# Third layer of a four-layer transformer: gate products between a projection's, a head's values as the stationary side, outputs turned afterwards

## The edit

The values now have no column of ones. A head's 64 values are the stationary side and the 128 columns of `cT` move; two heads write to the upper and lower 64 partitions of one bank. The sums over `cT` are products of their own with ones as the stationary side. Both results come out with positions on the free axis, so ScalarE and VectorE copy them to SBUF and TensorE turns them back (`turn_out`) ahead of the norm. The 16 gate products are dealt out, two behind each of the projection's four products (`project_k` with `beside`). The feed-forward projections of an element run two turns behind its scores instead of one; the loop has one turn more. The feed-forward normalisation moves from VectorE to GpSimd, and the first two layer-norms from GpSimd to VectorE. Of the eight centring products ahead of the loop, three move into its first turn.

```diff
...
+            def f_normalize(b):          # on GpSimd, before on VectorE
...
+            for w_ in range(B + 2):
+                if 0 < w_ <= B:
+                    f_normalize(w_ - 1)
...
+            def sums_out(b):             # on ScalarE
+                act.wait_ge(pv_done, 2 * (b + 1))
+                after(act, out_turned, b)
+                act.copy(numT[:, :, :].rearrange("p c s -> p (c s)"), ps_o[0][:, :]).then_inc(num_kept, 1)
...
+                act.wait_ge(out_turned, b + 1)
+                after(act, total_ready, b)
+                act.activation(square[:, :, :].rearrange("p k d -> p (k d)"), ps_o[1][:, :], ACT.Square).then_inc(square_ready, 1)
...
+            def keep_sums(b):            # on VectorE
+                vector.wait_ge(sums_done, b + 1)
+                after(vector, out_turned, b)
+                for k in range(TPB):
+                    ins = vector.tensor_copy(sumT[:, k * P:(k + 1) * P], ps_q[k][:, S + P:2 * S])
+                ins.then_inc(sums_kept, 1)
...
                 if now:
-                    norms(w_)
+                    keep_sums(w_)
                 if more:
                     maxima(w_ + 1)
+                if now:
+                    norms(w_)
+                if w_ >= 2:
+                    outputs(w_ - 2)
                 if now:
                     scale(w_)
                 if more:
                     tops(w_ + 1)
-                if w_ >= LAG:
-                    outputs(w_ - LAG)
+                if 0 < w_ <= B:
+                    mix(w_ - 1, 1, k_mixed)
+                    mix(w_ - 1, 0, r_mixed)
 
         @block.tensor
...
-            def values(b, n):
-                pe.wait_ge(cT_ready, HEADS * b + n + 1)
-                if n == 0:
-                    after(pe, h_ready, b)
-                at = n * VW
-                for k, c, lo in ((0, 0, 0), (1, 0, P), (1, 1, S)):
-                    ins = pe.matmul(ps_o[k][:, at:at + VW], cT[:, n, lo:lo + P], vaug[:, TPB * b + c, n, :],
-                                    start=c == 0, stop=c == k)
+            def values(b, c):
+                pe.wait_ge(cT_ready, HEADS * b + 2 * (c + 1))
+                after(pe, sums_read, b)
+                for t, to, lo in ((0, 0, 0), (0, P, P), (1, P, S)):
+                    for j in range(2):
+                        n = 2 * c + j
+                        ins = pe.matmul(ps_o[0][DH * j:DH * (j + 1), c * S + to:c * S + to + P], v[:, TPB * b + t, DH * n:DH * (n + 1)],
+                                        cT[:, n, lo:lo + P], start=t == 0, stop=t == (to > 0))
                 ins.then_inc(pv_done, 1)
+
+            def sums(b):
+                for k, t, lo in ((0, 0, 0), (1, 0, P), (1, 1, S)):
+                    for n in range(HEADS):
+                        ins = pe.matmul(ps_q[k][LINE * n:LINE * (n + 1), S + P:2 * S], G.const("ones")[:, 0:LINE],
+                                        cT[:, n, lo:lo + P], start=t == 0, stop=t == k)
+                ins.then_inc(sums_done, 1)
+
+            def turn_out(b):
+                pe.wait_ge(num_kept, b + 1)
+                pe.wait_ge(sums_kept, b + 1)
+                after(pe, h_ready, b)
+                for k in range(TPB):
+                    for c in range(DC):
+                        pe.transpose(ps_o[1][:, k * D + c * P:k * D + (c + 1) * P], numT[:, c, k * P:(k + 1) * P], ident)
+                for k in range(TPB):
+                    ins = pe.matmul(ps_o[0][:, HEADS * k:HEADS * (k + 1)], sumT[:, k * P:(k + 1) * P], ident[:, lines],
+                                    start=True, stop=True)
+                ins.then_inc(out_turned, 1)
...
+            def project_k(b, beside):
                 pe.wait_ge(k_mixed, b + 1)
...
+                for n in range(DC * DC):
+                    m, c = divmod(n, DC)
+                    ins = pe.matmul(ps_x[:, m * S:(m + 1) * S], w[:, 1, c, m * P:(m + 1) * P], mixed[:, 1, c, :],
+                                    start=c == 0, stop=c == DC - 1)
+                    if n == DC * DC - 1:
+                        ins.then_inc(k_done, 1)
+                    if beside:
+                        gate(beside, 2 * n)
+                        ins = gate(beside, 2 * n + 1)
...
             centre(0)
-            centre(1)
             turn_x(0)
-            centre(2)
-            centre(3)
             pe.wait_ge(gates_summed, 1)
             pe.wait_ge(laid, 1)
             gates(0)
-            for b in range(4, B):
-                centre(b)
+            centre(1)
+            centre(2)
             sum_up(0)
+            centre(3)
             turn_g(0)
+            centre(4)
             turn_m(0)
             turn_x(1)
...
-            for w_ in range(B + LAG):
+            for w_ in range(B + 2):
                 now, more = w_ < B, w_ + 1 < B
                 if now:
                     spread(w_, 0)
                     qk(w_, 0)
-                if more:
+                if w_ == 0:
+                    for b in range(5, B):
+                        centre(b)
+                    pe.wait_ge(v_ready, B)
+                if w_ >= 2:
+                    project_k(w_ - 2, w_ + 1 if more else None)
+                elif more:
                     gates(w_ + 1)
                 if now:
                     spread(w_, 1)
                     qk(w_, 1)
                     values(w_, 0)
-                    values(w_, 1)
-                if w_ >= LAG:
-                    turn_f(w_ - LAG)
-                if now:
-                    values(w_, 2)
-                    values(w_, 3)
-                if w_ >= LAG:
-                    project_k(w_ - LAG)
+                if w_ >= 2:
+                    project_r(w_ - 2)
                 if more:
                     sum_up(w_ + 1)
-                if w_ >= LAG:
-                    project_r(w_ - LAG)
+                if now:
+                    values(w_, 1)
+                    sums(w_)
                 if more:
                     turn_g(w_ + 1)
-                if w_ >= LAG:
-                    project_v(w_ - LAG)
+                if w_ >= 2:
+                    project_v(w_ - 2)
+                if now:
+                    turn_out(w_)
                 if more:
                     turn_m(w_ + 1)
+                if 0 < w_ <= B:
+                    turn_f(w_ - 1)
                 if w_ + 2 < B:
                     turn_x(w_ + 2)
```

More of the change, by code:

```diff
@@ L1807, in l2 @@
     HEADS, DH = 4, 64
-    VW = DH + 1
     LINE = 32
     BEYOND = 2.0e38
-    LAG = 1
     X, PS, name = G.X, G.PS, "l2_"
@@ L1819, in l2 @@
         ident_b, beyond = sb("ident_b", [P, P], BF16), sb("beyond", [P, P], BF16)
-        vaug = sb("vaug", [P, NT, HEADS, VW])
+        v = sb("v", [P, NT, D])
+        numT, sumT = sb("numT", [P, DC, S]), sb("sumT", [P, S])
         stats, moments = sb("stats", [P, 2, TPB, 6]), sb("moments", [P, B, TPB, 2])
@@ L1870, in _, with root_of, normalize @@
         def _(pool):
-            def normalize(b):
+            def root_of(b):
                 pool.wait_ge(var_ready, b + 1)
                 pool.tensor_tensor(rstd[:, b, :], var_eps[:, b, :], G.mhalf(TPB), ALU.pow).then_inc(rstd_ready, 1)
+            def normalize(b):
+                root_of(b)
                 pool.wait_ge(rstd_ready, b + 1)
@@ L1879, in normalize @@
                 ins.then_inc(xn_ready, 1)
-            def f_root(b):
+            def f_normalize(b):
                 pool.wait_ge(f_var_ready, b + 1)
                 pool.tensor_tensor(f_rstd[:, b, :], f_var_eps[:, b, :], G.mhalf(TPB), ALU.pow).then_inc(f_rstd_ready, 1)
+                pool.wait_ge(f_rstd_ready, b + 1)
+                after(pool, fT_done, b)
+                for i in range(TPB):
+                    ins = pool.tensor_scalar(fxn[:, i, :], X[:, TPB * b + i, :], f_moments[:, b, i, 0:1],
+                                             f_rstd[:, b, i:i + 1], ALU.subtract, ALU.mult)
+                ins.then_inc(fxn_ready, 1)
             def finish(b):
@@ L1899, in f_add @@
                 pool.tensor_tensor(x, x, out[:, :, :], ALU.add).then_inc(f_added, 1)
-            normalize(0)
-            normalize(1)
-            for w_ in range(B + LAG):
-                if w_ >= LAG:
-                    f_root(w_ - LAG)
+            for b in range(2):
+                root_of(b)
+            for w_ in range(B + 2):
+                if 0 < w_ <= B:
+                    f_normalize(w_ - 1)
                 if w_ + 2 < B:
@@ L1909, in _ @@
                     finish(w_)
-                if w_ >= LAG:
-                    f_add(w_ - LAG)
+                if w_ >= 2:
+                    f_add(w_ - 2)
             pool.wait_ge(f_added, B)
@@ L1972, in receptance @@
                 after(act, out_ready, b)
-                act.activation(recep[:, :, :].rearrange("p k d -> p (k d)"), ps_s[1][:, :], ACT.Sigmoid).then_inc(recep_ready, 1)
+                act.activation(recep[:, :, :].rearrange("p k d -> p (k d)"), ps_s[0][:, :], ACT.Sigmoid).then_inc(recep_ready, 1)
```

(123 more changed lines are left out.)

30 lines of the change are left out of this document (8 added, 22 removed).

## What the kernel has to compute

```python
def _mlstm_forward(q, k, v, ig_kernel, ig_bias, fg_kernel, fg_bias, outnorm_weight):   # 4 heads of 64
    gate_input = jnp.concatenate([q, k, v], axis=-1)
    igate = gate_input @ ig_kernel + ig_bias
    fgate = gate_input @ fg_kernel + fg_bias
    ...
    log_fg = jax.nn.log_sigmoid(fg)
    cums = ... # running sum of log_fg over the sequence, from 0
    fg_mat = cums[..., :, None] - cums[..., None, :]      # lower triangle, -inf elsewhere
    log_D = fg_mat + ig[..., None, :]
    max_log_D = jnp.max(log_D, axis=-1, keepdims=True)
    D = jnp.exp(log_D - max_log_D)
    qk = jnp.einsum('bnsd,bntd->bnst', qh, kh) / jnp.sqrt(jnp.float32(DH))
    C = qk * D
    normalizer = jnp.maximum(jnp.abs(C.sum(-1, keepdims=True)), jnp.exp(-max_log_D))
    h = jnp.einsum('bnst,bntd->bnsd', C / (normalizer + EPS_BACKEND), vh)
    h = h.transpose(0, 2, 1, 3)
    hn = (h - mean) * jax.lax.rsqrt(var + NORM_EPS) * outnorm_weight   # mean and var over a head's 64
    ...
def _reference_tuple_inner(x, W_r, W_k, W_v, mu_r, mu_k):
    x_prev = ...  # x one position earlier, 0 at the start
    xr = mu_r * x + (1.0 - mu_r) * x_prev
    xk = mu_k * x + (1.0 - mu_k) * x_prev
    r = jax.nn.sigmoid(jnp.einsum('btc,dc->btd', xr, W_r))
    k = jnp.einsum('btc,dc->btd', xk, W_k)
    out = r * jnp.einsum('btc,dc->btd', jnp.square(jax.nn.relu(k)), W_v)
    ...
x = x + _L2_xattn_ref(_layernorm(x, axis=-1), ctx_1024, ctx_1024, ...)
x = x + _L2_ffn_ref(_layernorm(x, axis=-1), ...)
```

## The kernel as it stood

| | |
|---|---|
| median of 3 runs | 1617.2 us (1611.79 to 1618.38) |
| the profiled execution: its time, its span | 1625.99 us, 1624.3 us |
| TensorE (PE) busy | 1343.7 us, 83% |
| VectorE (DVE) busy | 796.0 us, 49% |
| ScalarE (ACT) busy | 485.0 us, 30% |
| GpSimd (POOL) busy | 465.4 us, 29% |
| mean granted TensorE clock | 0.886 of full |

### Its profile

The page is one execution under the profiler, slowest core; times in us unless marked ns, Lnnn a source line. Parts: engine busy times, 40 slices in busy tenths (PEclk is TensorE's granted clock), DMA queues, the critical chain, the costliest instruction groups (busy, mean ns, idle before and its releaser), DMA issues. The chain is left out here.

```text
span 1624.3 us, 30533 instructions
## 1 busy us (share of the span) xinstructions
PE 1343.7 (83%) x9980; PEld 1083.0 (67%) x9980; DVE 796.0 (49%) x2559; ACT 485.0 (30%) x1096; POOL 465.4 (29%) x461
## 2 busy tenths in 40 slices
PE   5988899958888887988952999987888888889991
PEld 4766788945555566878842788865555656788881
DVE  5886344446667553424553344443555654333333
ACT  3654011115454430110101343433444543111010
POOL 1244422232224334241133233332222433211110
PEclk9999799979999898999975576767999999899996
DMA  9001343221013016534432000000000201334216
GB/s 299 1 28 41 123 144 121 70 71 40 21 34 122 25 41 213 169 102 139 139 101 71 1 1 1 1 1 19 15 8 21 99 28 38 113 106 135 81 43 217
DMA packets 87010, 123.58 MB, mean 76 GB/s; under 512 B 11536, under 2 KB 61456, under 8 KB 86640
## 3 DMA queue, kind: packets, MB, share of 16 engines
q1 hardware_dynamic: 49728, 56.10, 11.0%
q10 hardware_dynamic: 25824, 34.10, 6.6%
q0 software_dynamic: 11344, 31.92, 5.4%
HBM read 83.96 MB, written 38.13 MB: 75 GB/s over the span
## 5 line engine op out<-in xcount | busy, mean ns | idle before, releaser
L1304 PEld LDWEIGHTS bank<-f_xT,f_up 128*128 128x128 f32 x2144 | 262.5, 196 | 8.6 <-DVE f_xT L1186 3.2
L1304 PE MATMUL bank<-f_xT,f_up 128*128 128x128 f32 x2144 | 263.7, 280 | 2.1 <-DVE f_xT L1186 2.1
L375 DVE TENSOR_REDUCE mha_nmax<-bank 128x2 f32<-128x512 f32 x256 | 170.3, 687 | 164.2 <-PE bank L496 121.3
L1313 PE MATMUL bank<-f_down,f_hT 128*128 128x256 f32 x832 | 202.8, 387 | 15.2 <-DVE f_hT L1220 15.2
L496 PE MATMUL bank<-l_took,mha_q 32*128 32x256 f32 x1024 | 155.6, 423 | 60.9 <-DVE mha_nmax L375 45.0
L281 ACT ACTIVATE l_took<-bank 128x512 f32<-128x512 f32 x256 | 139.3, 598 | 159.5 <-PE bank L504 141.4
L1313 PEld LDWEIGHTS bank<-f_down,f_hT 128*128 128x128 f32 x832 | 152.2, 193 | 39.0 <-issue 21.5
L496 PEld LDWEIGHTS bank<-l_took,mha_q 32*128 32x128 f32 x1024 | 93.8, 194 | 102.6 <-DVE mha_nmax L375 64.1
L504 PE MATMUL bank<-l_took 32*128 32x256 f32 x1024 | 153.3, 418 | 2.2 <-DVE l_took L384 2.0
L1067 POOL DMA_INDIRECT yout<-f_y,f_to x66 | 63.5, 962 | 286.5 <-DVE f_y L1244 165.6
L1118 ACT ACTIVATE f_hT<-bank,f_b 128x128 f32<-128x128 f32 x148 | 46.4, 364 | 316.3 <-PE bank L1304 316.3
(11 more groups left out here) (286 smaller groups left out, 2428.9 us busy)
## 6 DMA issues: line engine op xcount, KB each, us to landing
f_up<-in_W ACTq DMA_DIRECT2D x26, 512.0 KB, 4.8
f_xt<-rows SPq DMA_DIRECT2D x88, 132.0 KB
f_down<-in_W ACTq DMA_DIRECT2D x20, 512.0 KB
f_xt<-rows SPq DMA_DIRECT2D x20, 264.0 KB, 2.7
ring<-yout SPq DMA_DIRECT2D x8, 512.0 KB, 4.2
mha_ctxT<-in_ctxT SPq DMA_DIRECT2D x16, 256.0 KB, 2.7
l_took<-yout SPq DMA_DIRECT2D x16, 256.0 KB, 5.7
f_up<-in_W SPq DMA_DIRECT2D x6, 512.0 KB
```

The lines of the kernel that those rows point to most:

```text
L375: vector.tensor_reduce(nmax[:, p, :, at], ps_s[n % 2][:, :].rearrange("p (k s) -> p k s", s=S), AX.X, ALU.min).then_inc(max_ready, 1)
L1304: ins = pe.matmul(into, up[q][i][:, c, m * P:(m + 1) * P], xT[:, c, :], start=c == 0, stop=c == DC - 1)
L1313: ins = pe.matmul(ps_y[:, 0:D], hT[:, m, :], down[q][:, m, :], start=m == 0, stop=m == HC - 1)
```

## A guess before measuring

The prediction took TensorE, and its clock, to bound the third layer. From 1617 us it took 18 for the turns and 5 for the start and added 3 for the end: 1597 us, range 1564 to 1618.

## Measured

Change in run time: +1.6%.

The changed kernel took 1643.9 us (median of 10 runs, 1632.3 to 1652.5) beside 1617.4 us (1610.0 to 1624.2) for the kernel before: a ratio of 1.0159, 95% interval 1.0129 to 1.0188. It is slower by 26 us, clear of the noise, though by less than the 2% from which the prediction's chances call a kernel slower. Some executions of a kernel are over 1.5% slower than its fastest: the ratios in this document leave these out and so are not quite the quotients of the medians, and the traced executions of two experiments, mix first (1636.6 us) and GpSimd held (1648.0 us), are such, so that their gains are read from the ratios and only the order of events from their traces.

A forecast was written before the change was run, and what follows sets the result against it.

The forecast's parts named there:

- the prediction's chances: For the whole kernel against the one before: faster 0.66, same 0.19, slower 0.15.
- the clock: TensorE in the third layer: granted clock 0.72, about 13.7 us a turn at half clock; the change can raise it.
- the 6.9 us that a turn would save at full clock: Third layer's turns: saving if wholly at full clock; about a third was to stay, 2.3 us a turn, 18 us.
- a wait of 2 us: TensorE, each turn, ahead of the projection: the norm waits for a turning, with low clock around the wait.
- The gates: TensorE's 8-column gates, behind which the clock fell, now stand between 256-column products; this can give clock.
- the chain from the turning to the mix: Before the next projection: squares, reduction, root, scaling and then the mix, some 6 us.
- the 4 reckoned: TensorE's turns and scores, about 4 us, to fill the time of norm and mix before the next projection.
- the 55 us that full clock would be worth: Third layer: the saving over eight turns if each ran wholly at full clock.
- The values: TensorE's values took 2 x 2.82 us at half clock; new products, sums and turning back about the same in all.
- The start: Ahead of the turns, 24 us with 18.24 us of TensorE work: loses perhaps 5 us by three centrings moved.
- The end: After the loop's former last turn: the additional turn costs 3 us.
- The other side: Ahead of the projection: a 4 us wait keeps half clock through it; turn 25.5 us, kernel 1627 us; slower 0.15.

The follow-up runs named there:

- mix first: The changed kernel with VectorE's mix moved ahead of the scaling of the norm: 0.9987 to the kernel before, 1627.8 us.
- GpSimd held: The changed kernel with GpSimd beginning the norm's gain and additions to x only after VectorE's mix: 0.9997 to the kernel before, 1625.3 us.

## Afterwards

### Why the prediction was wrong

The forecast was 1597 us, 20 us faster than before; the kernel took 1643.9 us beside 1617.4, a ratio of 1.0159, 26 us slower. Two things are to be told apart: why time was lost, and why the gain did not come.

**The main cause of the loss** is that GpSimd's additions to x run at the same time as VectorE's mix, which the change moved behind the norm that releases them. They stretch a mix operation from 0.48 to 1.37 us (medians), and TensorE waits for it ahead of the projection: in the traces 22.0 us over the layer instead of 2.3. A kernel with the whole change, in which GpSimd only starts these additions after the mix, took 1625.3 us beside 1627.0 for the kernel before (0.9997, interval 0.9961 to 1.0034). A kernel with the mix ahead of the norm's scaling instead took 1627.8 us (0.9987). Either edit wins back about 1.6%, the whole loss. That it is the wait that costs agrees with a third kernel, where the mix stayed as slow but the 16 gate products ran during the wait: 1.0024. Not settled is a part of the size: in the traces the first two edits shorten the wait by 12 and 16 us, while the ratios give back 26 and 28 us.

**The step of the prediction that failed** is the clock. Of the 6.9 us that a turn would save at full clock, a third, 2.3 us a turn or 18 us in all, was to stay in spite of a wait of 2 us. The wait had about that size, 2.2 us a turn in three turns, and nothing of the saving stayed: the stretch at half clock grew from 13.6 to 17.0 us a turn, the mean granted clock was 0.71 before and after, and the turns between the first scores and the last took 20.7 us more instead of 18 less. Nor did the gain come where the wait was taken away: these kernels were level with the one before (0.9987 and 0.9997), with clocks of 0.70 and 0.71. So the wait was not all that held the clock down; the order of the products did too (see *The gates*).

The Trainium skill, SBUF — State Buffer, section "Summary: rules for kernel authors", says that where a VectorE instruction has two inputs in SBUF and a GpSimd instruction reads SBUF, the one that is issued second is blocked until the first has finished. The trace agrees for the large operations: both tensors of the mix lie in SBUF, and four of its operations took 4.58 us, as long as the three GpSimd operations on 128x512 beside them (4.49 us). Where the mix had been put first, the weighting of the scores, which has one input in PSUM, ran beside a GpSimd operation and kept its 0.51 us (two in 1.02 us). Beside GpSimd's root on 128x8 the trace does not show such a block (last section). The runs show that the two slow each other when they run together; that the port is the reason was not tried apart.

Point by point:

- *The wait.* The prediction had TensorE wait 2 us a turn ahead of the projection, because the norm now stands behind a turning and the mix behind the norm. In five turns it waited 2.0, 2.8, 2.0, 1.7 and 1.6 us. The size was right by luck: the chain from the turning to the mix was put at 6 us and took 7.9 (1022.34 to 1030.27), since the first two mix operations alone took 2.8 us instead of about 1, and TensorE had products and shorter waits for 6.3 us of it (1022.34 to 1028.60) instead of the 4 reckoned. The order itself costs little: with GpSimd held the mix still stands behind the norm, and in one turn the wait was 0.22 us. The prediction had no term for two engines that slow each other. It did not foresee either that TensorE would wait a further 0.9 us a turn for ScalarE's copy of the turned feed-forward input.
- *The clock.* A turn went from 23.8 to 27.75 us, of which 2.85 us is more idle time of TensorE and 1.1 us more busy time; the prediction had no row that showed the clock rise in the new order, only the 55 us that full clock would be worth.
- *The gates.* The prediction counted on 8-column gates being harmless between 256-column products. Dealt out at half clock, projection and gates took 6.85 us (1002.54 to 1009.39) and the clock was still at half behind them; it rose only some 6 us later, within the next projection. With the gates in a row ahead of the projection the clock was full right behind it, at 0.76 over three turns. With the mix put first as well, so that no wait for the mix is left in the turns, it was 0.82 with the gates in a row and 0.70 with them dealt out. That the dealt-out gates keep the clock down is thus seen in the traces; what it costs in time is not settled, since with the mix first the kernel took 0.9987 with the gates dealt out and 0.9962 with them together, and the intervals overlap.
- *The values.* Here the prediction was right that the work hardly shrinks and that the gain would be clock, but it did not price this part by itself. (Before, an element's values took 2.82 and 2.66 us, not twice 2.82.) Values, sums and turning alone, in the order of before, took 1615.3 us beside 1627.0 (0.9936, interval 0.9903 to 0.9968), with a clock of 0.87 in the turns. This part of the change is a gain; the rest of it loses more.
- *Start and end.* The start was to become 5 us shorter and took 3.5 us more (20.1 to 23.6 us); the clock in it was 0.51 instead of 0.76. That this comes of the centrings that no longer run ahead of the loop was argued and not tried. The end was to cost 3 us and cost 6.7 (33.3 to 40.0). With the mix first it was 35.3 us, so part of it is the slow mix again. Start and end together are 12 us off, about a quarter of the miss.
- *The other side.* The prediction named a wait of 4 us that holds the clock at half through the projection as the strongest way to slower, at 25.5 us a turn and 1627 us. The clock is at half through the projection, but with a wait of only 2.2 us; at 27.75 us a turn and with the dearer start and end this way was 17 us too cheap.

### What to carry to other kernels

When an operation moves on one engine, look at what the other engines do in its new place: here VectorE's operations with two inputs in SBUF took almost three times as long (0.48 to 1.37 us) while GpSimd worked on SBUF tensors, and one wait on GpSimd won back all of a 1.6% loss. A term that only shrinks another term's gain hides its own risk: price a new wait against the trace without the hoped-for clock. Test the parts of a large change alone; here the values and their turning gained 0.6% and the rest of the change lost 2.2% on top.

### What the runs showed that was not expected

- VectorE was not slowed beside GpSimd's root (1.66 us on 128x8). With the mix ahead of the norm's scaling, the subtraction ahead of the mix, with its inputs in SBUF, took its usual 0.68 us within the root, and the mix began at 1023.79 us, 0.4 us before the root ended, and took 1.67 us for four operations. Beside GpSimd's operations on 128x512 these four took 4.58 us.
- The kernel with values alone had TensorE idle for 2.2 us a turn instead of 0.45, and a shorter turn (22.5 instead of 23.8 us), at a clock of 0.87 instead of 0.71: for this layer TensorE's share of busy time is no measure of how well it goes.
